# A macaron transformer block on one core: a fifth PSUM bank for the ring of scores, and turned maxima and outputs in the two banks of the shifted scores

## The edit

The ring of scores and jobs gets a fifth bank, the one that turned maxima and turned outputs had. These now take their turns with the shifted scores in those two banks: a list of all uses in the order of the program gives each use its bank, and each use waits until the one two places before it has been read.

```diff
--- before.py
+++ after.py
@@ -78,7 +78,7 @@
 
 
 STEPS = [(slot, i) for slot in range(KV) for i in range(UNITS_S)]
-S_BANKS, P_BANKS = 4, 2
+S_BANKS, P_BANKS = 5, 2
 VALUES_AT = [3, 5, 7, 9]
 OUTPUTS_AT, HEADS_AT = 2, 3
 MAXIMA_AT = 5
@@ -140,6 +140,24 @@
         for key in ([JOBS[step]] if step in JOBS else []) + [("s",) + step] if b < B and present(key[0], b)]
 
 
+def p_uses():
+
+    uses = []
+    for b in range(B + 1):
+        for slot, i in STEPS if b < B else STEPS[:DRAIN_SLOTS * UNITS_S]:
+            at = KV * b + slot
+            if i == MAXIMA_AT and live(b, slot - 1):
+                uses.append(("m", at - 1))
+            if i == OUTPUTS_AT and live(b, slot - 4):
+                uses.append(("o", at - 4))
+            if i < UNITS_P and live(b, slot - 2):
+                uses.append(("p", UNITS_P * (at - 2) + i))
+    return uses + [("o", KV * B - 2), ("o", KV * B - 1)]
+
+
+P_RING = p_uses()
+
+
 def build(nc, x, wq, wk, wv, wproj, w_gate, s_gate, w_up, s_up, w_down, s_down, rope, out):
     with ExitStack() as ctx:
         def sb(name, shape, dt=F32):
@@ -152,8 +170,9 @@
         gu_bank = bank[0:4]
         tr_bank = bank[4:6]
         down_bank = bank[6:8]
-        p_bank = bank[S_BANKS:6]
-        pv_bank, m_bank = bank[6], bank[7]
+        s_bank = bank[0:4] + bank[7:8]
+        p_bank = bank[4:6]
+        pv_bank = bank[6]
 
 
         X = sb("X", [P, B * NT, C])
@@ -282,7 +301,16 @@
         def ring_bank(b, key):
             if b == B:
                 return tr_bank[key[1]]
-            return bank[RING.index((b,) + key) % S_BANKS]
+            return s_bank[RING.index((b,) + key) % S_BANKS]
+
+        def p_ring_bank(kind, at):
+            return p_bank[P_RING.index((kind, at)) % P_BANKS]
+
+        def p_read_done(kind, at):
+
+            if kind == "p":
+                return exp_done, at + 1
+            return (mT_done if kind == "m" else y_done), PRIMED + at + 1
 
         def read_done(b, key):
 
@@ -568,6 +596,15 @@
                         before = RING[at - S_BANKS]
                         done, count = read_done(before[0], before[1:])
                         pe.wait_ge(done, count)
+                    elif at == S_BANKS - 1:
+                        pe.wait_ge(x_done, PRIMED + X_PER_CHUNK * B)
+
+                def take_p_bank(kind, at):
+                    use = P_RING.index((kind, at))
+                    if use >= P_BANKS:
+                        done, count = p_read_done(*P_RING[use - P_BANKS])
+                        pe.wait_ge(done, count)
+                    return p_bank[use % P_BANKS]
 
                 def transposes(src, acc, k, ready):
                     for t in range(NT):
@@ -626,25 +663,19 @@
                 def maxima(b, g):
                     at = KV * b + g
                     pe.wait_ge(ml_done, PRIMED + at + 1)
-                    if at >= 3:
-                        pe.wait_ge(y_done, PRIMED + at - 2)
-                    elif at >= 1:
-                        pe.wait_ge(mT_done, PRIMED + at)
-                    else:
-                        pe.wait_ge(x_done, PRIMED + X_PER_CHUNK * B)
-                    pe.matmul(m_bank[:, 0:P], mpad[g % 2][:, :], ident_b[:, :], start=True, stop=True).then_inc(mT_ready, 1)
+                    acc = take_p_bank("m", at)
+                    pe.matmul(acc[:, 0:P], mpad[g % 2][:, :], ident_b[:, :], start=True, stop=True).then_inc(mT_ready, 1)
 
                 def shifted(b, g, i):
                     at = KV * b + g
                     w = UNITS_P * at + i
                     if i == 0:
                         pe.wait_ge(m_rows[g % 2], 16 * PARTS * (at // 2 + 1))
-                    if w >= P_BANKS:
-                        pe.wait_ge(exp_done, w - P_BANKS + 1)
+                    acc = take_p_bank("p", w)
                     blocks = prob_units()[i]
                     for a, (h, kt, col) in enumerate(blocks):
                         n = T - P * kt
-                        last = pe.matmul(p_bank[w % P_BANKS][:, col:col + n],
+                        last = pe.matmul(acc[:, col:col + n],
                                          kst[0:QROWS + PARTS, b % 2, g, P * kt:P * kt + P],
                                          qst[0:QROWS + PARTS, 4 * g + h, P * kt:T],
                                          start=(a == 0), stop=(a == len(blocks) - 1), skip_group_check=True)
@@ -667,10 +698,9 @@
                 def outputs(b, g):
                     at = KV * b + g
                     pe.wait_ge(o_done, PRIMED + at + 1)
-                    pe.wait_ge(mT_done, PRIMED + min(at + 3, KV * B))
-                    pe.wait_ge(y_done, PRIMED + at)
+                    acc = take_p_bank("o", at)
                     for j in range(NT):
-                        last = pe.transpose(m_bank[:, P * j:P * j + P], o_sb[b][:, P * j:P * j + P], ident[:, :])
+                        last = pe.transpose(acc[:, P * j:P * j + P], o_sb[b][:, P * j:P * j + P], ident[:, :])
                     last.then_inc(oT_ready, 1)
 
                 def group(b, g):
@@ -994,8 +1024,9 @@
                     at = KV * b + g
                     dve.wait_ge(oT_ready, at + 1)
                     dve.wait_ge(y_done, PRIMED + at)
-                    o = m_bank[:, :].rearrange("p (j h d) -> p j h d", j=NT, h=4)
-                    dve.reciprocal(rec[:, :], m_bank[:, HD:512:VW]).then_inc(rec_done, 1)
+                    acc = p_ring_bank("o", at)
+                    o = acc[:, :].rearrange("p (j h d) -> p j h d", j=NT, h=4)
+                    dve.reciprocal(rec[:, :], acc[:, HD:512:VW]).then_inc(rec_done, 1)
                     dve.wait_ge(rec_done, at + 1)
                     inv = rec[:, :].rearrange("p (j h a) -> p j h a", j=NT, a=1).to_broadcast([P, NT, 4, HD])
                     dst = ytok[:, :, 64 * g:64 * g + 64].rearrange("p j (h d) -> p j h d", h=4)
@@ -1225,7 +1256,7 @@
                     act.wait_ge(mT_ready, PRIMED + at + 1)
                     if at >= 2:
                         act.wait_ge(m_rows[g % 2], 16 * PARTS * (at // 2))
-                    act.activation(mT[:, g % 2, :], m_bank[0:PARTS * HEADS, 0:P], ACT.Copy).then_inc(mT_done, 1)
+                    act.activation(mT[:, g % 2, :], p_ring_bank("m", at)[0:PARTS * HEADS, 0:P], ACT.Copy).then_inc(mT_done, 1)
 
                 def exps(b, g, i):
                     at = KV * b + g
@@ -1233,7 +1264,7 @@
                     act.wait_ge(p_ready, w + 1)
                     if i == 0 and at >= 2:
                         act.wait_ge(pv_done, PRIMED + at - 1)
-                    act.activation(pT[:, g % 2, i, :], p_bank[w % P_BANKS][:, :], ACT.Exp,
+                    act.activation(pT[:, g % 2, i, :], p_ring_bank("p", w)[:, :], ACT.Exp,
                                    scale=float(HD) ** -0.5).then_inc(exp_done, 1)
 
                 def read_job(b, key):
```

## The computation

```python
def _L0_attn_ref(x, Wq, Wk, Wv, Wproj):   # 16 heads of 16, 4 key/value heads
    ...
    q = _rope(q)
    k = _rope(k)
    ...
    scores = jnp.einsum('bhqd,bhkd->bhqk', q, k) * scale
    scores = jnp.where(causal, scores, jnp.finfo(scores.dtype).min)
    attn = jax.nn.softmax(scores, axis=-1)
    y = jnp.einsum('bhqk,bhkd->bhqd', attn, v)
    y = y.transpose(0, 2, 1, 3).reshape(b, t, c)
    return y @ Wproj
...
# x: (4, 512, 256) float32; the FFN has 704 hidden rows, int32 weights with a scale per row
x = x + 0.5 * _L0_ffn_ref(_layernorm(x, axis=-1), ...)
x = x + _L0_attn_ref(_layernorm(x, axis=-1), ...)
x = x + 0.5 * _L0_ffn_ref(_layernorm(x, axis=-1), ...)
return x
```

## Where the time went without the edit

| | |
|---|---|
| time, median of 3 runs | 410.18 us (408.26 to 411.27) |
| profiled execution: time, span | 412.69 us, 411.0 us |
| granted TensorE clock, mean | 0.949 |
| PE busy | 351.2 us (85%) |
| DVE busy | 285.3 us (69%) |
| ACT busy | 213.8 us (52%) |
| POOL busy | 201.5 us (49%) |
| 180 to 210 us: PE, DVE, ACT, POOL busy | 27.89, 22.90, 18.74, 20.92 us |

### One profiled run, no edit

How to read it: one execution, slowest core, us unless ns; L and a number is a source line. 1 busy time by engine, 2 the same in 40 slices (tenths; PEclk the granted TensorE clock), 3 DMA queues, 4 the chain that set the end, 5 groups by cost and what they waited for, 6 DMA issues and landing times.

```text
span 411.0 us, 6752 instructions
## 1 busy us (share of the span) xinstructions
PE 351.2 (85%) x2360; PEld 235.8 (57%) x2375; DVE 285.3 (69%) x582; ACT 213.8 (52%) x385; POOL 201.5 (49%) x240
## 2 busy tenths in 40 slices
PE   1697999998386888899889897899999999999992
PEld 1676878877253434544446353654463498777782
DVE  4864599878479667798676986688864345868642
ACT  2756353556123655667536675366657744343440
POOL 6138255588606882557814686322312343444451
PEclk9999899999688888999989999899999999999996
DMA  8900000113741324225232152411000000101011
GB/s 259 283 3 0 0 2 0 28 26 120 230 124 43 123 94 144 67 72 165 76 130 66 24 171 93 154 41 41 4 1 3 2 1 2 52 2 51 1 53 54
DMA packets 24307, 28.79 MB, mean 70 GB/s; under 512 B 5072, under 2 KB 20432, under 8 KB 24272
## 3 DMA queue, kind: packets, MB, share of 16 engines
q1 hardware_dynamic: 24272, 28.33, 23.0%
HBM read 13.44 MB, written 11.53 MB: 61 GB/s over the span
## 4 chain that ended last, share of the span: by engine, by line
PE 35%; DVE 14%; POOL 12%; issue 6%; DMA 5%; ACT 5%; SPq 4%; another core or an unknown queue 1%; POOLq 0%; DVEq 0%; ACTq 0%
PE bank L424 8%; PE bank L662 6%; PE bank L426 5%; POOL hl L1382 4%; PE bank L647 4%; PE bank L618 4%; DMA q_swap<-q_raw 4%; PE bank L428 4%; DVE mneg L975 4%; SPq L373 3%; ACT pT L1236 2%; POOL parts L1364 2%; POOL q_swap L1366 2%; POOL q_swap L1369 2%; PE bank L574 2%
## 5 line engine op out<-in xcount | busy, mean ns | idle before, releaser
L975 DVE TENSOR_REDUCE mneg<-bank 128x1 f32<-128x384 f32 (+3 forms) x176 | 106.6, 636 | 39.0 <-PE bank L623 36.1
L1236 ACT ACTIVATE pT<-bank 128x512 f32<-128x512 f32 x160 | 90.6, 595 | 50.2 <-PE bank L647 49.8
L1382 POOL TENSOR_TENSOR hl<-hf,hh 128x512 fp32r<-128x512 f32 (+1 forms) x48 | 64.7, 1351 | 76.5 <-ACT hh L1172 76.5
L1431 POOL TENSOR_SCALAR_AFFINE_SELECT pT<-pT 128x512 f32<-128x512 f32 x64 | 39.7, 634 | 79.9 <-ACT pT L1236 79.7
L618 PE MATMUL bank<-kst,qst 96*128 96x128 bf16 (+3 forms) x256 | 65.4, 315 | 13.9 <-DMA qst<-expand 7.4
L424 PE MATMUL bank<-xh,guh 128*128 128x512 f32 x176 | 72.1, 409 | 2.0 <-DVE hf L864 1.8
L426 PE MATMUL bank<-xl,guh 128*128 128x512 f32 x176 | 69.8, 397 | 0.0
L647 PE MATMUL bank<-qst,kst 99*128 99x512 bf16 (+3 forms) x256 | 62.6, 310 | 8.0 <-ACT pT L1236 4.8
L864 DVE SCALAR_TENSOR_TENSOR hf<-bank,s_gu,sg 128x512 f32<-128x512 f32 (+1 forms) x48 | 35.7, 746 | 37.6 <-ACT sg L1164 17.4
L424 PE MATMUL bank<-dh,hh 128*128 128x256 f32 (+1 forms) x192 | 50.8, 298 | 8.1 <-POOL hl L1382 7.9
L1172 ACT ACTIVATE hh<-hf 128x512 fp32r<-128x512 f32 (+1 forms) x48 | 30.2, 631 | 49.7 <-DVE hf L864 41.9
(11 more groups left out here) (139 smaller groups left out, 521.2 us busy)
## 6 DMA issues: line engine op xcount, KB each, us to landing
qst<-expand SPq DMA_DIRECT2D x16, 384.0 KB, 4.0
expand<-parts SPq DMA_DIRECT2D x12, 384.0 KB, 3.0
q_swap<-q_raw SPq DMA_DIRECT2D x24, 128.0 KB, 2.4
expand<-parts SPq DMA_DIRECT2D x12, 256.0 KB, 3.2
out_dram<-X SPq DMA_DIRECT2D x4, 512.0 KB, 3.0
X<-L_attn_x_dram SPq DMA_DIRECT2D x1, 1536.0 KB, 9.6
expand<-parts SPq DMA_DIRECT2D x12, 128.0 KB, 3.1
kst<-expand SPq DMA_DIRECT2D x4, 384.0 KB, 3.4
```

The costliest lines, as they stand in the source:

```text
L975: dve.tensor_reduce(mneg[:, g % 2, heads[0]:heads[-1] + 1, j], acc[:, 0:keys * len(heads)].rearrange("p (a k) -> p a k", k=keys), AX.X, AL ...
L1236: act.activation(pT[:, g % 2, i, :], p_bank[w % P_BANKS][:, :], ACT.Exp, scale=float(HD) ** -0.5).then_inc(exp_done, 1)
L1382: pool.tensor_tensor(hl[0:rows, i, :], hf[0:rows, i % 2, :], hh[0:rows, i, :].bitcast(F32), ALU.subtract).then_inc(hl_done, 1)
L1431: pool.affine_select(out=view, in_=view, compare_op=ALU.is_ge, fill=0.0, base=0, pattern=[[0, count], [1, P]], channel_multiplier=-1).then ...
```

## Forecast, written ahead of the run

The prediction took TensorE as nearly the bound in the attention stage. From 410.2 us it added 22 us (division wait) and 6 us (maxima's turn) and took off 8 us (fewer reduction waits): 430 us, 416 to 443 us for 8 times in 10.

## Measured

Change in run time: +10.3%.

| | before | changed |
|---|---|---|
| time, median | 410.73 us (4 runs) | 455.98 us (4 runs, 449.43 to 459.02) |
| ratio | | 1.1032 (95% interval 1.0958 to 1.1107) |
| profiled execution: time, span | 412.69, 411.0 us | 456.73, 454.9 us |
| granted TensorE clock, mean | 0.949 | 0.911 |
| PE busy | 351.2 us | 369.4 us |

The change makes the kernel slower by a tenth: 45 us by the medians, 42 us by the ratio, which leaves out the two longest of the four runs (the profiled one is one of them). Of the 43.9 us between the two profiled spans, TensorE stands still for 25.7 us more and is busy for 18.2 us more with the same matmuls.

The account below looks back on a forecast made before the run.

Parts of the forecast that it names:

- the gain of a fifth bank is small: Attention stage: a fifth scores bank can only relieve waits for VectorE's reductions, mostly hidden; matmuls waited 2.9 us in 150 us.
- The wait for the division, taken as 12 x 1.85 = 22 us: Step 3: shifted scores wait until VectorE divides the outputs turned at step 2; twelve groups, 1.85 us each, 22 us lost.
- The maxima's turn at steps 5 and 6, taken as 6 us: Step 5's shifted scores need the exponential of step 4, not step 3; 0.5 us on average x 12, 6 us lost.
- The 8 us given back: Fewer waits for reductions, as VectorE catches up after each stall and has five banks: 8 us gained, between 3 and 25.

## Afterwards

### Why the prediction was wrong

The main cause of the loss is one wait. The work on each attention group's slot runs in steps 0 to 10, and in step 3 TensorE may not write the shifted scores before VectorE has divided the outputs turned in step 2, whose bank they now take. With this wait alone added to the kernel before, and no bank moved, it took 445.93 us against 410.96 us; with the whole change but without this wait it took 415.32 us against 455.98 us. So the wait is worth 35 to 41 of the 45 us. The change was forecast to be slower, for this reason, but at 430 us with a range up to 443 us. The sum's terms made 20 us, all of it time in which TensorE stands still. The profiles show 25.7 us more of standing still and 18.2 us more of matmuls at work, and for the second the sum had no term.

- **That the gain of a fifth bank is small** was right. From 110 to 340 us matmuls waited only 4.7 us for the maxima in the kernel before, and 2.3 us in the changed kernel. The changed kernel without the wait for the division, with five banks, took 415.32 us; with four banks and only the maxima sharing it was 419.63 us. That is about 4.3 us, with overlapping intervals.

- **The wait for the division, taken as 12 x 1.85 = 22 us,** had its mechanism right and its length too short for the changed kernel, whose first 12 waits took 29.3 us in all, 2.4 us each. With the wait alone added to the kernel before, the 12 took 23.8 us, close to the estimate, and TensorE stood still for 19.7 us more in all. The 1.85 us were the mean of two slots. In the changed kernel VectorE often lies further behind than in those: in the longest wait it had yet to split maxima and reduce four units of scores, and TensorE stood for 4.06 us. With the division moved two maxima ahead in VectorE's order, TensorE waited 12.5 us in place of 30.7 us (all 14 waits) and the kernel took 429.36 us.

- **The clock was left out, and this is the step that failed most.** In the changed kernel the same matmuls are busy for 369.4 us, not 351.2 us: 18.2 us that no term of the sum held. Even with the wait alone, whose length the sum had nearly right, they were busy for 365.7 us, 14.5 us more than before. The trace of the changed kernel shows one place: TensorE stood from about 271 to 275 us at a full grant (2.4 GHz), and from 276 to 278 us it worked at a grant of 0.50 (1.2 GHz) until the clock came back by 279 us. The matmuls of the values in 512 columns, which come next after the wait, took 630 ns on average in the attention's steady part before and 798 ns after. A run that fills the waits shows that the clock follows from standing still: with five matmuls whose result nobody reads put into 12 of the waits, TensorE was busy for 346.0 us beside the new ones, in place of 365.7 us, and the grant was 1.00 from 162 to 347 us, against 0.91 from 162 to 364 us with the waits empty. That kernel did more and took 431.05 us, not 445.93 us, while idle and new matmuls together, 11.1 + 14.9 us, were the 26.0 us of the empty waits. The 346.0 us are also less than the 351.2 us before the change, whose grant in that part was 0.98; so the 14.5 us above, and not the whole 19.7 us, are what the wait alone cost by the clock. The Trainium skill, in the page "TensorE: Matmul & The Clock Gate", section "What's actually happening", says that "the default state is throttled, and activity releases the throttle"; these runs agree, with the mean grant at 0.919 in the kernel with the wait and 0.966 in the one with the wait filled.

- **The maxima's turn at steps 5 and 6, taken as 6 us,** was about right for the turn alone: with only the maxima sharing the two banks the kernel took 419.63 us against 410.96 us, 8.7 us (ratio 1.018, interval 1.007 to 1.029), and TensorE's matmuls waited 11.3 us in place of 3.5 us for exponentials, which is the wait that was foreseen. As a term added to the first wait it is not borne out: in the changed kernel shifted scores waited 4.1 us for exponentials, and 4.8 us in the kernel before.

- **The 8 us given back,** because VectorE has caught up after each wait, was too much. The matmuls' wait for maxima was only 4.7 us before and fell by 2.4 us. The larger figure drawn on, the 23.1 us that weight loads waited for maxima from 150 to 300 us, is 28.2 us from 110 to 340 us, and 6.8 us there in the changed kernel; but matmuls still running had hidden most of that wait.

Put together from the runs: the wait alone is 35 us, of which some 15 us are the clock. The other 10 us of the 45.3 us are in part explained. Between the profiled spans of the kernel with the wait alone and of the changed kernel, 9.7 us, TensorE is not busy for 6.0 us more, of which 4.7 us are longer waits for the division (30.7 us in place of 26.0 us), and busy for 3.7 us more. That the 8.7 us of the maxima's turn would nearly fill this gap proves nothing, as the changed kernel doesn't show that wait. Whether five banks, with the wait in place, make it longer (455.98 us with five, 449.51 us with four, overlapping intervals) isn't settled.

### What to carry to other kernels

Before a PSUM bank is shared between two uses, look at who reads it last and what stands ahead of that reader in its own engine's order: here a division of 0.7 us stood behind up to four maxima, 2.34 us together, and the engine that feeds everything waited for it. A new wait on TensorE must be priced twice where it is microseconds long: the idle time, and matmuls near its end at half the clock. With the wait alone TensorE was not busy for 79.5 us in place of 59.8 us, and filling the waits with matmuls that nobody reads took 14.9 us off the kernel. If a bank must be shared, move its reader ahead in that order first: moving it ahead of two maxima gave back 27 us here.

### What the hardware showed beyond that

The lower grant comes late, and not always at the same place of a wait. In the wait of 4.06 us of the changed kernel the records show a grant of 1.00 until TensorE works again, and then 0.50 for some 3 us of work. A wait of 3.38 us ended at 260.17 us, and TensorE then worked for over 1 us at 1.00 before the grant fell, after 261.5 us. In a wait of 3.43 us that ended at 241.69 us it fell after 241.0 us, while TensorE still stood (window, length, PE busy, clock, DMA share, GB/s):

```profile
240.50:241.00 0.50, 0.00 (x0) 1.00 0.00 0
241.00:241.50 0.50, 0.00 (x0) 0.72 0.00 0
241.50:242.00 0.50, 0.31 (x1) 0.50 0.00 0
...
261.00:261.50 0.50, 0.50 (x9) 1.00 0.00 0
261.50:262.00 0.50, 0.50 (x7) 0.70 0.00 0
```

Nor does it need a wait that long: in the kernel with the wait alone none of the waits for the division was over 2.4 us, and its granted clock was 0.919 over the run, against 0.966 with the waits filled.

In the changed kernel VectorE's small operations that split the maxima (128x16, SBUF to SBUF) mostly took 0.17 us, but 1.23 and 1.19 us at 269.54 and 270.81 us, ahead of the longest wait, where each ended within 0.06 us of the GpSimd tensor_tensor that had begun just before it (269.47 + 1.27 and 270.70 + 1.25 us), while the four reductions from PSUM that followed, the first beside a third such operation (GpSimd, 272.04 to 273.33 us), took 2.34 us together; one takes 0.54 to 0.69 us. The Trainium skill, in the page "SBUF — State Buffer", section "SBUF: two separate sides", calls the port pair that the two engines share an exclusive lock, held for a whole instruction; the trace agrees. The operations of the split add up to 23.2 us in the changed kernel and 17.4 us before, over 16 slots. That some of these microseconds made the waits for the division longer is likely from the timeline, but no run took them away.
